# VectorE issues the scaling of unrouted rows, the next input's normalisation and its masks ahead of the picked queries

## Chip, cores and metric

The kernel runs on one core of one Trainium2 chip. The metric is the device time of one execution in microseconds. The kernel before takes 2032.89 us, the median of three runs (2032.77 to 2033.28).

## What is computed

Two layers follow each other on 128 samples of 64 nodes with 384 features: a graph attention with a mask, then an encoder layer with a router. Cut to what matters:

```python
x = x + gnn(layernorm(x), adj)        # q, k, masked softmaxes, two products with x and g_x1
x = x + ffn(layernorm(x))

def ffn(hidden):                      # D = 384, 12 heads of 32, F = 1536
    normed = ln(hidden) * g1 + b1
    scores = sigmoid(normed @ Wr + br)
    idx = top_k(-scores, k=10 of 64)  # the routed ("picked") rows of each sample
    attn_out = softmax(q @ k.T / sqrt(32)) @ v @ Wo + bo
    pooled = sum(scores / sum(scores) * normed)
    mix_out = (normed + scores * pooled) @ Wm + bm
    h = hidden + where(picked, attn_out, mix_out)
    return h + gelu(ln(h) @ W1 + bf1) @ W2 + bf2
```

Only the picked rows use attention, so their queries alone are computed. All other rows take `mix_out`.

## The kernel before

The 8192 rows are worked off in 16 groups of 512 rows (8 samples, 4 tiles of 128 rows). The program has two stages. The first does graph attention and routed attention for all groups, the second the feed-forward part. Each engine has its own queue, written out by hand, and the queues meet through semaphores that count groups.

In the first stage a function `both(a, b, nxt)` writes one lap for each engine. In a lap three groups are worked on at once: group `a` in graph attention, group `b` = a - 1 in the routed attention, and `nxt` = a + 1, whose input is normalised. There are 15 laps: one by hand, 13 in a loop, and a last one (`both(15, 14, None)`) that has no next input. An opening for group 0 stands ahead of them, and a closing for the attention of group 15 behind them. The second stage begins behind the closing.

The steps of a lap that matter here:

- TensorE: `gather` and `pooled_rows(b)` (L1261, L1268), `first_g(a)` in four parts of nine matmuls (L1138 on `w3t`), `picked_queries(b)` (L1283, into bank 4) behind the third of them, then after the fourth `attn_logits(b)` (L1292, 48 short passes of 64 columns, which wait for `q_taken`), `ng(a)` (L1212), `prob_t(b)` (L1300, waits for `prob_ready`), `values(b, (3,))`, `second_g(a)`.
- VectorE: `x_stats(nxt)` (L663 to L675) ends in `var_ready`; `queries(b)` (L877) takes the picked queries out of the bank, adds the bias, writes `q_blk` and signals `q_taken`, having waited for `q_mm`; `unrouted(b)` (L866) scales the mixed rows by the unrouted flag and adds `hid`, having waited for `pool_mm`; `x_rows(nxt)` (L682) writes the normalised rows `xn`, having waited for `rstd_ready`; `masks(nxt)` (L701 to L710) makes the masks and the prior's logits from `adj_in`; `logits(b)` (L887, L888) waits for `lg_mm` of TensorE; `probabilities(b)` (L894 to L896) waits for ScalarE's exponential and signals `prob_ready`.
- GpSimd: two additions of `g_sb` to `xg` (L384), each of which waits for a tile that ScalarE took (`g_taken`), then `rstd(nxt)` (L371), which computes the reciprocal root for `x_rows` and signals `rstd_ready`, then the other two additions.

```python
                    def both(a, b, nxt):            # GpSimd
                        if a is not None:
                            add_g(a, (0, 1))
                        if nxt is not None:
                            rstd(nxt)
                        if a is not None:
                            add_g(a, (2, 3))
                            rstd_twice(a)
```

Of the kernel before, what the change touches and what calls it, by code (L numbers as in the profile page):

```python
# [67 lines left out]
def program(nc, x, adj, gW1, gb1, gW2, gb2, gW3, gb3, gW4, gb4, g1, b1, g2, b2, Wr, br, Wq, bq, Wk, bk,  # L68
# [12 lines left out]
    with ExitStack() as ctx:  # L81
# [165 lines left out]
        with ExitStack() as c1:  # L247
# [20 lines left out]
            def sm(i):  # L268
                return small[:, i, :]
# [20 lines left out]
            with nc.Block() as block:  # L290
# [347 lines left out]
                def _(dve):  # L638
# [7 lines left out]
                    def stepper(name, g, per, first):  # L646

                        if first:
                            count[name] = 0

                        def step(ins):
                            count[name] += 1
                            ins.then_inc(q[name], 1)
                            dve.wait_ge(q[name], g * per + count[name])
                        return step

                    def wide(a):

                        return a.unsqueeze(2).to_broadcast([a.shape[0], T, L])
# [37 lines left out]
                    def masks(g):  # L697

                        step = stepper("norm_step", g, NORM_STEPS, False)
                        dve.wait_ge(q["adj_loaded"], g * 16 + 16)  # L700
                        nc.vector.tensor_scalar(keep[:, 0, :, :], adj_in[:, :, :], 0, None, ALU.not_equal)  # L701
                        nc.vector.tensor_scalar(keep[:, 1, :, :], adj_in[:, :, :], 1, None, ALU.not_equal)
                        nc.vector.tensor_scalar(neg[:, 0, :, :], adj_in[:, :, :], 0, NEG, ALU.is_equal, ALU.mult)
                        step(nc.vector.tensor_scalar(neg[:, 1, :, :], adj_in[:, :, :], 1, NEG, ALU.is_equal, ALU.mult))

                        nc.vector.scalar_tensor_tensor(out=prior[:, :, :], in0=adj_in[:, :, :], scalar=6.0, in1=neg[:, 0, :, :],
                                                       op0=ALU.mult, op1=ALU.add).then_inc(q["adj_read"], 1)
                        dve.wait_ge(q["adj_read"], g + 1)
                        step(nc.vector.tensor_reduce(sm(ROW_MAX), prior[:, :, :], AX.X, ALU.max))
                        nc.vector.tensor_tensor(prior[:, :, :], prior[:, :, :], wide(sm(ROW_MAX)), ALU.subtract)\  # L710
                            .then_inc(q["logits_ready"], 1)

                    def lows(banks, part, hi_sem, lo_sem, g, cs=range(C)):

                        for c in cs:
                            dve.wait_ge(q[hi_sem], g * 3 + c + 1)
                            nc.vector.tensor_tensor(part[1][:, c, :], bank[banks[c]][:, :], part[0][:, c, :], ALU.subtract)\  # L717
                                .then_inc(q[lo_sem], 1)
# [23 lines left out]
                    def x_and_bias(g):  # L742
                        dve.wait_ge(q["x_loaded"], g * 16 + 16)
                        nc.vector.tensor_tensor(xg[:, :, :], x_in[:, :, :], g_bias[:, :].unsqueeze(1).to_broadcast([P, T, D]),
                                                ALU.add).then_inc(q["xg_ready"], 1)
# [57 lines left out]
                    def normalise_twice(g):  # L803
                        dve.wait_ge(q["rstd1_ready"], g + 1)
                        nc.vector.tensor_tensor(sm(BOTH_RSTD), sm(X1_RSTD), sm(HID_RSTD), ALU.mult).then_inc(q["both_ready"], 1)
                        dve.wait_ge(q["both_ready"], g + 1)

                        for t in range(T):
                            nc.vector.tensor_scalar(nh[:, t, :], x1[:, t, :], mvh[:, t, 0:1], small[:, BOTH_RSTD, t:t + 1],
                                                    ALU.subtract, ALU.mult).then_inc(q["nh_ready"], 1)  # L810
                        for t in range(T):
                            ins = nc.vector.tensor_scalar(hid[:, t, :], x1[:, t, :], mvh[:, t, 0:1], small[:, X1_RSTD, t:t + 1],
                                                          ALU.subtract, ALU.mult)
                        ins.then_inc(q["hid_ready"], 1)

                    def scores(g):

                        step = stepper("attn_step", g, ATTN_STEPS, True)
                        dve.wait_ge(q["z_exp"], g + 1)  # L820
                        step(nc.vector.tensor_scalar(sm(SCORE), sm(EXP_Z), 1.0, None, ALU.add))
                        step(nc.vector.reciprocal(sm(SCORE), sm(SCORE)))
                        nc.vector.tensor_tensor(diag, node.unsqueeze(1).to_broadcast([P, T, L]), wide(sm(SCORE)), ALU.mult)\
                            .then_inc(q["score_diag"], 1)
# [44 lines left out]
                    def queries(g):  # L869

                        dve.wait_ge(q["q_mm"], g + 1)
                        qp = bank[4][:, 0:C * GB * K].rearrange("p (c b k) -> p b c k", c=C, b=GB)

                        blk = q_blk[:, :, :, :, :, :].rearrange("p b c a h k -> p b (c a) h k")
                        for h in range(HC):
                            r = slice(h * DH, (h + 1) * DH)
                            ins = nc.vector.tensor_tensor(blk[r, :, 0:C * C:C + 1, h, :], qp[r, :, :, :],  # L877
                                                          bqT[r, :].unsqueeze(1).unsqueeze(3).to_broadcast([DH, GB, C, K]), ALU.add)
                        ins.then_inc(q["q_taken"], 1)
# [41 lines left out]
                    def both(a, b, nxt):  # L921
                        if b is not None:
                            normalise_twice(b)
                        if b is not None:
                            lows((4, 5, 6), NHT, "nht_hi", "nht_lo", b)
                        if a is not None:
                            att_logits(a)
                            x_and_bias(a)
                            att_product(a)
                        if b is not None:  # L930
                            scores(b)
                        if a is not None:
                            att_blocks(a)
                        if b is not None:
                            picks(b)
                        if a is not None:
                            lows((1, 2, 3), XT, "y_hi", "y_lo", a)
                        if nxt is not None:
                            x_stats(nxt)
                        if b is not None:  # L940
                            queries(b)
                            unrouted(b)
                        if nxt is not None:
                            x_rows(nxt)
                            masks(nxt)
                        if b is not None:
                            logits(b)
                            probabilities(b)
                        if a is not None:
                            lows((0, 1, 2), TT, "ng_hi", "ng_lo", a)  # L950
                        if nxt is not None:
                            shared_logit(nxt)
                        if a is not None:
                            x1_take(a, (0, 1))
                            x1_stats_open(a, 0)
                            x1_stats_open(a, 1)
                        if b is not None:
                            pv_take(b)
                        if a is not None:
                            x1_take(a, (2,))  # L960
                            x1_stats_open(a, 2)
                        if b is not None:
                            row_take(b)
                        if nxt is not None:
                            xt_lo(nxt, (0,))
                        if a is not None:
                            x1_take(a, (3,))
                        if nxt is not None:
                            xt_lo(nxt, (1, 2))
                        if a is not None:  # L970
                            x1_stats(a)
                        if b is not None:
                            merge(b)
# [102 lines left out]
                    def opening():  # L1076
# [48 lines left out]
                        shared_logit(1)  # L1125

                    over_groups(dve, opening, both, closing)

                @block.tensor
# [601 lines left out]
```

## Time and profile before

| what | value |
|---|---|
| median of three runs | 2032.89 us |
| the profiled execution: its own time | 2033.25 us |
| the profiled execution: span from first to last instruction | 2031.4 us |
| mean granted TensorE clock | 0.975 |
| TensorE busy / weight loads | 1947.3 us (96%) / 1731.9 us (85%) |
| VectorE / ScalarE / GpSimd busy | 1264.0 / 561.0 / 134.1 us |

The first stage reaches from about 125 us (first lap) to about 1110 us (end of the last lap), the closing to about 1195 us, and the second stage from there to the end. Busy shares are of the whole span.
### The profile page before, as it was taken

What the parts mean: (1) busy time and instruction counts of PE and PEld (TensorE: products, weight loads), DVE (VectorE), ACT (ScalarE), POOL (GpSimd) and SP (SyncE); (2) the same over time, 40 slices, a digit from 0 to 9 for tenths busy, and PEclk for the clock granted to TensorE, in tenths of its full rate; (3) what the DMA queues carried; (4) which work ended last, traced back from release to release, by engine and by line L of the source; (5) the groups of instructions that cost most, each with busy time, mean ns of one, the idle gap of its engine ahead of it and who ended that gap; (6) DMA issues with size and microseconds to landing.
All of it is one profiled execution on the core that took longest, in us unless ns stands there. A gap on an engine that the chain in (4) does not pass through costs nothing. (4 is left out here: it accounts for less than half of the span.)

```text
span 2031.4 us, 31890 instructions
## 1 busy us (share of the span) xinstructions
PE 1947.3 (96%) x12036; PEld 1731.9 (85%) x12036; DVE 1264.0 (62%) x3048; ACT 561.0 (28%) x1062; POOL 134.1 (7%) x132
## 2 busy tenths in 40 slices
PE   7899999999999999999998969999999999999999
PEld 5788888888888888888887859999999999999998
DVE  4877877787778777878786354444444444444443
ACT  3333333333333333333332221111111111111111
POOL 2101010101010101010101000000000000000000
PEclk9999999999999999999999769999999999999999
DMA  4101100110011011101100311111111111111110
GB/s 130 35 19 50 50 31 18 49 49 31 18 49 49 18 32 49 49 2 47 49 32 26 125 53 45 39 41 37 44 45 46 46 46 46 46 46 40 43 42 31
DMA packets 68786, 88.59 MB, mean 44 GB/s; under 512 B 14051, under 2 KB 68326, under 8 KB 68742
## 3 DMA queue, kind: packets, MB, share of 16 engines
q1 hardware_dynamic: 67058, 87.64, 12.9%
q0 software_dynamic: 336, 0.14, 0.1%
q8 instruction: 29, 0.48, 0.1%
q10 hardware_dynamic: 1348, 0.21, 0.1%
q14 instruction: 15, 0.12, 0.0%
HBM read 50.24 MB, written 37.75 MB: 43 GB/s over the span
## 5 line engine op out<-in xcount | busy, mean ns | idle before, releaser
L1682 PE MATMUL bank<-w2s,hid 128*128 128x384 f32 x2304 | 439.8, 339 | 0.0
L1682 PEld LDWEIGHTS bank<-w2s,hid 128*128 128x128 f32 x2304 | 406.4, 188 | 14.0 <-DVE hid L1607 0.5
L1605 DVE CAST hid<-kT 128x512 fp32r<-128x512 f32 x192 | 82.2, 428 | 432.8 <-ACT kT L1580 432.8
L1580 ACT ACTIVATE kT<-bank,hb 128x512 f32<-128x512 f32 x192 | 132.3, 689 | 668.8 <-PE bank L1670 668.8
L1670 PE MATMUL bank<-nht,w1s 128*128 128x512 f32 x864 | 217.3, 396 | 0.0
L1670 PEld LDWEIGHTS bank<-nht,w1s 128*128 128x128 f32 x864 | 161.8, 189 | 29.9
L1670 PE MATMUL bank<-wk,w1s 128*128 128x512 f32 x576 | 149.4, 394 | 0.0
L1607 DVE TENSOR_TENSOR hid<-kT,hid 128x512 fp32r<-128x512 f32 x192 | 132.9, 692 | 6.6
L1138 PE MATMUL bank<-wv,nht 128*128 128x384 f32 x576 | 129.0, 374 | 0.0
L1670 PEld LDWEIGHTS bank<-wk,w1s 128*128 128x128 f32 x576 | 106.7, 188 | 17.2
L1138 PE MATMUL bank<-w3t,xt 128*128 128x384 f32 x576 | 115.2, 344 | 0.1
L1138 PE MATMUL bank<-w4t,tt 128*128 128x384 f32 x576 | 112.1, 343 | 0.7 <-DVE tt L717 0.7
L1138 PEld LDWEIGHTS bank<-wv,nht 128*128 128x128 f32 x576 | 109.7, 209 | 0.8
L1138 PE MATMUL bank<-wmr,nht 128*128 128x386 f32 x576 | 107.5, 345 | 0.0
L1138 PEld LDWEIGHTS bank<-w3t,xt 128*128 128x128 f32 x576 | 98.5, 188 | 10.1 <-issue 9.4
L1138 PEld LDWEIGHTS bank<-wmr,nht 128*128 128x128 f32 x576 | 102.4, 191 | 1.4 <-DVE nht L717 0.4
L1138 PE MATMUL bank<-xt,wa 128*128 128x512 f32 x432 | 103.2, 394 | 0.4 <-DVE xt L723 0.3
L1138 PE MATMUL bank<-nht,wk 128*128 128x512 f32 x432 | 103.2, 395 | 0.0
L1138 PEld LDWEIGHTS bank<-w4t,tt 128*128 128x128 f32 x576 | 100.9, 191 | 1.8 <-DVE tt L717 0.9
L1138 PEld LDWEIGHTS bank<-xt,wa 128*128 128x128 f32 x432 | 79.7, 188 | 25.1 <-issue 8.1
L384 POOL TENSOR_TENSOR xg<-xg,g_sb 128x384 f32<-128x384 f32 x64 | 64.3, 1005 | 534.9 <-ACT g_sb L458 534.9
L1138 PEld LDWEIGHTS bank<-nht,wk 128*128 128x128 f32 x432 | 81.0, 188 | 18.0
(263 smaller groups left out, 2769.5 us busy)
## 6 DMA issues: line engine op xcount, KB each, us to landing
x_in<-in_x SPq DMA_DIRECT2D x16, 768.0 KB, 4.7
x_scratch<-x SPq DMA_DIRECT2D x16, 768.0 KB, 5.0
h_scratch<-y_sb SPq DMA_DIRECT2D x16, 768.0 KB, 3.6
hid<-h_scratch SPq DMA_DIRECT2D x16, 768.0 KB, 4.5
x<-x_scratch SPq DMA_DIRECT2D x16, 768.0 KB, 6.2
out<-y_sb SPq DMA_DIRECT2D x16, 768.0 KB, 3.6
raw_w<-in_L_gnn_W SPq DMA_DIRECT2D x4, 576.0 KB, 9.4
w_raw<-in_L_ffn_W SPq DMA_DIRECT2D x1, 2304.0 KB
```

The costliest lines, as they stand in the source:

```text
L384: nc.gpsimd.tensor_tensor(xg[:, t, :], xg[:, t, :], g_sb[:, t, :], ALU.add).then_inc(q["g_added"], 1)
L1138: mm = nc.tensor.matmul(out, lhs[a][c], rhs[b][c], start=(c == 0 and i == 0), stop=(c == C - 1 and i == 2))
L1580: nc.scalar.activation(hid_f[:, m % R3, :], bank[4 + m % 2][:, :], ACT.Gelu, bias=hb[:, m:m + 1]).then_inc(mlp["gelu_done"], 1)
L1605: nc.vector.tensor_copy(HID[0][:, m % R3, :], hid_f[:, m % R3, :]).then_inc(mlp["h_hi"], 1)
L1607: nc.vector.tensor_tensor(HID[1][:, m % R3, :], hid_f[:, m % R3, :], HID[0][:, m % R3, :], ALU.subtract)\
L1670: mm = nc.tensor.matmul(bank[4 + m % 2][:, :], W1S[a][:, c, m * P:(m + 1) * P], NT2B[odd][b][c], start=(c == 0 and i == 0), stop=(c == C - ...
L1682: mm = nc.tensor.matmul(bank[t][:, 0:D], HID[a][:, k % R3, ts], W2S[b][:, k, :], start=(k == 0 and i == 0), stop=(k == FC - 1 and i == 2))
```

## The change

In VectorE's lap, `queries(b)` is moved behind `unrouted(b)`, `x_rows(nxt)` and `masks(nxt)`. Nothing is added or removed, the closing keeps its order, and the other engines' queues keep theirs.

```diff
                         if nxt is not None:
                             x_stats(nxt)
                         if b is not None:
-                            queries(b)
                             unrouted(b)
                         if nxt is not None:
                             x_rows(nxt)
                             masks(nxt)
+                        if b is not None:
+                            queries(b)
                         if b is not None:
                             logits(b)
                             probabilities(b)
```

The first place is VectorE's queue in a lap that has a next input (14 of the 15 laps; this is the first one). L663 to L675 belong to `x_stats`, L877 is `queries`, L866 `unrouted`, L682 `x_rows`, L701 to L710 `masks`, L887 `logits`. Before:

```order
L675 TENSOR_SCALAR small<-mv 128x4
L877 TENSOR_TENSOR q_blk<-bank,cols 32x8x3x10 x4
L866 SCALAR_TENSOR_TENSOR y_sb<-y_sb,small,hid 128x384 x4
L682 TENSOR_SCALAR xn<-x_in,mv,small 128x384 x4
L701 TENSOR_SCALAR keep<-adj_in 128x256
L702 TENSOR_SCALAR keep<-adj_in 128x256
L703 TENSOR_SCALAR neg<-adj_in 128x256
L704 TENSOR_SCALAR neg<-adj_in 128x256
L706 SCALAR_TENSOR_TENSOR prior<-adj_in,neg 128x256
L709 TENSOR_REDUCE small<-prior 128x4
L710 TENSOR_TENSOR prior<-prior,small 128x256
L887 TENSOR_REDUCE small<-bank 120x8
```

The same place in the changed kernel:

```order
L675 TENSOR_SCALAR small<-mv 128x4
L866 SCALAR_TENSOR_TENSOR y_sb<-y_sb,small,hid 128x384 x4
L682 TENSOR_SCALAR xn<-x_in,mv,small 128x384 x4
L701 TENSOR_SCALAR keep<-adj_in 128x256
L702 TENSOR_SCALAR keep<-adj_in 128x256
L703 TENSOR_SCALAR neg<-adj_in 128x256
L704 TENSOR_SCALAR neg<-adj_in 128x256
L706 SCALAR_TENSOR_TENSOR prior<-adj_in,neg 128x256
L709 TENSOR_REDUCE small<-prior 128x4
L710 TENSOR_TENSOR prior<-prior,small 128x256
L877 TENSOR_TENSOR q_blk<-bank,cols 32x8x3x10 x4
L887 TENSOR_REDUCE small<-bank 120x8
```

The four instructions of L877, on which TensorE's `attn_logits` waits, moved behind fifteen others, of which the four of L682 wait for GpSimd.

The second place is the last lap, which has no next input, as a piece of the difference:

```order
 L717 TENSOR_TENSOR xt<-bank,xt 128x512 x3
+L866 SCALAR_TENSOR_TENSOR y_sb<-y_sb,small,hid 128x384 x4
 L877 TENSOR_TENSOR q_blk<-bank,cols 32x8x3x10 x4
-L866 SCALAR_TENSOR_TENSOR y_sb<-y_sb,small,hid 128x384 x4
 L887 TENSOR_REDUCE small<-bank 120x8
```

There only `unrouted` stands ahead of `queries`.

## Rows read from the trace of the kernel before

**Rows 1.** The page, busy times of the engines and the granted clock in 40 slices.

```profile
PE 1947.3 (96%) x12036; PEld 1731.9 (85%) x12036; DVE 1264.0 (62%) x3048; ACT 561.0 (28%) x1062; POOL 134.1 (7%) x132
...
PEclk9999999999999999999999769999999999999999
```

**Rows 2.** Waits of PE, 120 to 1110 us: who waited for whom, total, times, longest.

```profile
PE bank L1300 <- DVE kT L896: 36.6, 15, 2.5
```

**Rows 3.** Timeline of one lap: start us, us, instructions, [idle before <-what ended it].

```profile
599.52 0.83 PE L1268 MATMUL bank<-y_sb,pool_w 128*32 128x384 f32 x8
...
605.80 1.81 PE L1138 MATMUL bank<-w3t,xt 128*128 128x384 f32 x9
606.04 1.65 DVE L877 TENSOR_TENSOR q_blk<-bank,cols 32x240 f32<-32x240 f32 x4 [6.38 <-PE bank L1283]
...
607.73 2.95 DVE L866 SCALAR_TENSOR_TENSOR y_sb<-y_sb,small,hid 128x384 f32<-128x384 f32 x4
...
607.75 5.25 PE L1292 MATMUL bank<-kT,q_blk 128*120 128x64 f32 x48
...
610.60 1.64 DVE L682 TENSOR_SCALAR xn<-x_in,mv,small 128x384 f32<-128x384 f32 x4
...
612.84 2.90 PE L1212 MATMUL bank<-NT,g_sb 128*128 128x128 f32 x24
...
614.45 0.69 DVE L887 TENSOR_REDUCE small<-bank 120x8 f32<-120x512 f32 x1
...
618.27 1.06 PE L1300 MATMUL bank<-cst,kT 120*128 120x120 f32 x4 [2.53 <-DVE kT L896]
```

**Rows 4.** Timeline of the last lap, VectorE behind `attn_logits` of PE.

```profile
1085.65 5.25 PE L1292 MATMUL bank<-kT,q_blk 128*120 128x64 f32 x48
...
1090.94 0.69 DVE L887 TENSOR_REDUCE small<-bank 120x8 f32<-120x512 f32 x1 [2.36 <-PE bank L1292]
```

**Rows 5.** Timeline of GpSimd in the lap of rows 3.

```profile
603.42 1.00 POOL L384 TENSOR_TENSOR xg<-xg,g_sb 128x384 f32<-128x384 f32 x1 [2.90 <-ACT g_sb L458]
604.38 1.02 POOL L371 TENSOR_TENSOR small<-small,singles 128x4 f32<-128x4 f32 x1
605.38 1.00 POOL L384 TENSOR_TENSOR xg<-xg,g_sb 128x384 f32<-128x384 f32 x1
...
608.21 1.00 POOL L384 TENSOR_TENSOR xg<-xg,g_sb 128x384 f32<-128x384 f32 x1 [1.83 <-ACT g_sb L458]
```

**Rows 6.** Timeline of the opening: L682 behind GpSimd's L371, and beside its additions.

```profile
18.90 1.04 POOL L371 TENSOR_TENSOR small<-small,singles 128x4 f32<-128x4 f32 x1 [7.15 <-DVE small L675]
...
19.98 1.65 DVE L682 TENSOR_SCALAR xn<-x_in,mv,small 128x384 f32<-128x384 f32 x4 [1.23 <-POOL small L371]
...
71.84 2.13 POOL L384 TENSOR_TENSOR xg<-xg,g_sb 128x384 f32<-128x384 f32 x2
...
73.04 2.32 DVE L682 TENSOR_SCALAR xn<-x_in,mv,small 128x384 f32<-128x384 f32 x4
```

**Rows 7.** One line's instructions (L866): shortest, median, longest ns; and the closing's four.

```profile
L866 DVE SCALAR_TENSOR_TENSOR y_sb<-y_sb,small,hid x64: 605/614/1359, 128.2 to 1156.0; 128x384 f32<-128x384 f32 x64
...
1154.43 2.21 DVE L866 SCALAR_TENSOR_TENSOR y_sb<-y_sb,small,hid 128x384 f32<-128x384 f32 x4
```

**Rows 8.** Two laps as stretches: length, PE busy (instructions), granted clock, DMA share, GB/s.

```profile
606.04:674.80 68.76, 66.09 (x475) 0.98 0.11 36
674.80:742.21 67.41, 64.74 (x475) 1.00 0.11 37
```

**Rows 9.** PE in the closing (timeline), and a stretch within L1292 with its clock.

```profile
1154.45 9.86 PE L1292 MATMUL bank<-kT,q_blk 128*120 128x64 f32 x48 [1.75 <-DVE q_blk L877]
...
1157.00:1160.00 3.00, 3.00 (x17) 0.50 0.69 201
```

**Rows 10.** Transposes of 128 columns at the lower clock, and in a usual lap.

```profile
1113.51 3.26 PE L1228 MATMUL bank<-cst,nh 128*128 128x128 f32 x12 [4.40 <-DVE nh L809]
...
641.43 1.60 PE L1228 MATMUL bank<-cst,nh 128*128 128x128 f32 x12
```

## Prediction

> **What bounds the kernel.** I read the page first. TensorE is busy 96% of the span and VectorE 62% [rows 1], so VectorE's time is worth something only where TensorE waits for it. The waits of TensorE in the first stage name one such place: `prob_t` waits for `probabilities`, 36.6 us in 15 laps [rows 2], 2.53 us in all but the last. A lap's timeline shows why [rows 3]. VectorE stands idle for 6.38 us until the picked queries are there, then issues `queries`, `unrouted`, `x_rows` and `masks`. TensorE is done with `attn_logits` at 607.75 + 5.25 = 613.00, but `logits` begins only at 614.45, since VectorE is still at the masks. In the last lap, which has no `x_rows` and no masks, `logits` begins 0.04 us after `attn_logits` ends [rows 4]. A third view is needed, the granted clock by lap [rows 8]: a lap is 67.41 us long at clock 1.00, but 68.76 us at 0.98. Of the 14 laps with a next input nine read 0.98 (68.76 to 68.99 us) and five 1.00 (67.40 or 67.41 us). In the former the clock is at its lower level, 1.2 GHz, for a few microseconds just after the 2.53 us of idle. Such a spell costs about 1.5 us.
>
> **The change, part by part.** Nothing is added, so all cost is in order. I count from 606.04, where `queries` begins in the lap shown. TensorE's time points, relative to it: `pooled_rows` ends at -5.69, the fourth `first_g` at 1.57, `attn_logits` runs 1.71 to 6.96, `ng` from 6.80 to 9.70, `prob_t` begins at 12.23 [rows 3].
>
> *`unrouted` ahead.* It needs `pool_mm`, hence starts at about -5.6. Its four instructions take 2.95 us in the lap but 2.21 in the closing, and the longest of one is 1359 ns beside a median of 614 [rows 7]: in each lap one of them is held for 0.74 us while GpSimd adds [rows 3, 5]. At the new place GpSimd's first addition is over, and it ends at about -3.4.
>
> *`x_rows` ahead.* This is the step that I expect to spoil the change. It waits for `rstd`, and GpSimd's L371 runs at 604.38 to 605.40, back to back behind the second addition [rows 5], so it ends at -0.64. Its queue is not changed. In the opening L682 starts 0.04 us after L371 ends [rows 6]. So VectorE waits again, from -3.4 to -0.6, and with `queries` queued behind it. Four instructions take 1.64 us [rows 3]. GpSimd's third addition begins at the same moment [rows 5]; where L682 ran beside two additions in the opening it took 2.32 us [rows 6]. I take that: end at 1.7.
>
> *`masks` ahead.* From the end of `x_rows` (612.24) to the start of `logits` (614.45) are 2.2 us [rows 3]. GpSimd's fourth addition begins at 2.17 [rows 5], in their midst, and I add one such hold, 0.7 us, where the bounds are 0 and 0.75: end at 4.6.
>
> *`queries` behind.* Another 1.65 us: end at 6.3 instead of 1.65. So `attn_logits` starts at about 6.4 instead of 1.71, and TensorE is idle from 1.57 to 6.4, some 4.8 us in one piece. Without the two holds it would start at 5.0, after 3.4 us of idle.
>
> *The clock behind that idle.* At 2.53 us of idle the clock fell in nine laps of 14 [rows 8], so at 3.4 to 4.8 us I expect it in all. What then runs is `attn_logits`, and the closing shows that pair: behind an idle of 1.75 us its 48 passes took 9.86 us, twice their 5.25, and with TensorE busy for 3.00 of 3.00 us the clock still reads 0.50 [rows 3, 9]. Its short passes did not bring the clock back there. So `attn_logits` ends at 6.4 + 9.9 = 16.3 (upper level: 11.7). The Trainium skill ("TensorE: Matmul & The Clock Gate", Part 1, What's actually happening) says that the array is throttled by default and activity releases it; by that rule back-to-back passes would bring the clock back, and the time would be that of the first rival. The row of the closing speaks against it, and I go by the row.
>
> *`logits` to `prob_t`.* `logits` now starts when `attn_logits` ends, and from its start to `prob_t` it is 618.27 - 614.45 = 3.82 us [rows 3]: ready at 20.2.
>
> *`ng`.* It runs in the meantime, 2.90 us at the upper level. 128-column transposes took 3.26 us at the lower level beside 1.60 [rows 10], so at most 5.8 us: TensorE is free between 19.2 and 22.1, and `prob_t` begins between 20.2 and 22.1. I take the middle, 21.1, since denser work should bring the clock back part of the way.
>
> *Sum.* `prob_t` begins at 21.1 instead of 12.23, 8.9 us later. Everything of the lap behind it on TensorE follows it, and the next lap too, as no wait is left to take it up: ScalarE and VectorE wait for TensorE there. 14 laps give 124.6 us. Off go the nine spells that were paid before, 13.5 us, since little idle is left ahead of `prob_t`. The last lap gains and loses nothing: `unrouted` fits into the idle, `queries` starts when it did, and `logits` waited for TensorE already [rows 4]. The net is +111 us against the profiled execution's own 2033.25 us, hence **2144 us**; that execution is 0.36 us over the median, which is nothing here.
>
> Hidden at no cost: the earlier `xn` and `adj_read` bring no load forward, since SP's load of x waits for `xg_ready` as well, which comes later in the next lap. `y_sb` is scaled earlier, and nobody waits for it before `merge`. GpSimd's additions may be held by VectorE in turn, by less than 1 us, and `x1_take` needs them over 10 us later.
>
> Bounds of this case: without the two holds 1.4 us less in each lap, 2124 us. If the clock falls only halfway through `attn_logits`, 2.3 us less again, 2092 us. If all of `ng` is slow (1.0 more) and the nine matmuls behind it at twice their 1.81 us [rows 3] as well (1.8 more), 39 us more, 2183 us.
>
> **Rivals.**
>
> *The clock recovers soon* (or falls late). TensorE stalls as above, but the lower level lasts no longer than now. `prob_t` comes at 5.0 + 5.25 + 3.86 = 14.1 without the holds, or at 15.5 with them: 1.9 to 3.3 us late. A spell in 14 laps instead of nine adds 5 x 1.5 = 7.5 us. That gives +34 to +54, 2067 to 2087 us. For it speaks that the spells of the laps before cost 1.5 us only [rows 8], but behind them comes long matmul work, not L1292. Against it speaks the closing [rows 9].
>
> *Faster: `rstd` is not late.* If `rstd_ready` came by -3.4, VectorE would work through its 6.38 us of idle. `unrouted` (2.2), `x_rows` (1.64), `masks` (2.2) and `queries` (1.65) from -5.6 end at 2.1, or 2.8 with a hold. TensorE would lose 0.5 to 1.2 us ahead of `attn_logits`, `logits` would follow it at 7.5 to 8.2 instead of 8.41, and `prob_t` would gain 0.2 to 0.9 us. The idle would be split into two short pieces, and the nine spells would be gone, 13.5 us. In all 16 to 26 us less, about 2012 us. The decision lies at the moment at which L371 ends: from about -2.5 on, each microsecond that it is later is one that `queries` is later. GpSimd's rows put it at -0.64 [rows 5]. That they are rough is all that speaks for this rival.
>
> *No change.* The order on VectorE changes as the listing shows, so that the edit does nothing is excluded. A net of zero needs `rstd` some 1.5 us earlier than its row and no fall of the clock.
>
> **How the numbers follow.** I give the forecast 0.66, the rival with a soon recovering clock 0.26, faster 0.05, no change 0.03. Two executions of this kernel differ by less than 0.2% (4 us), and that is the bound for "same". Both likely cases are slower, hence 0.92. The range has to hold 0.8: it takes in the forecast's bounds up to 2183 and reaches down through the first rival to 2067.
>
> **What would show each step.** In the profile after: VectorE idle ahead of L682, put down to GpSimd's L371, some 2.8 us in each of 14 laps; TensorE's longest wait at L1292 for L877, 3.4 to 4.8 us in each, and the one at L1300 below 1 us; L1292 at 9 to 10 us for its 48 passes, with a granted clock of 0.50 in it; laps of some 76 us. L1292 at 5.25 us would make the first rival right. L682 starting right behind L866, and laps below 67.4 us, would make the forecast wrong in its main step.

## The result

The changed kernel takes 2129.53 us (median of four runs, 2126.96 to 2131.0) against 2033.09 us before: a ratio of 1.0466 over all runs, 95% interval 1.0445 to 1.0487 (the two medians alone give 1.0474). It is slower by 4.7%. The profiled execution took 2131.0 us with a span of 2129.1 us, against 2033.25 us before; the sums below are made between these two. The forecast was 2144 us with a range of 2067 to 2183.

The page of the changed kernel, busy times and granted clock, beside [rows 1]:

```profile
PE 2018.2 (95%) x12036; PEld 1805.1 (85%) x12036; DVE 1269.0 (60%) x3048; ACT 563.1 (26%) x1062; POOL 137.3 (6%) x132
...
PEclk8989988988988998898899968999999999999999
```

The instruction counts are the same, yet TensorE is busy 71 us longer, and the slices of the first stage that read 9 now read 8 again and again. The same work is done at a lower clock. The waits of TensorE in the first stage (who waited for whom, total, times, longest) say where it begins, beside [rows 2]:

```profile
PE bank L1293 <- DVE q_blk L877: 64.8, 14, 4.6
PE bank L1301 <- DVE kT L896: 1.1, 1, 1.1
```

The stretch is 120 to 1200 us here. The old wait ahead of `prob_t` is gone from all laps but the last. A new one stands ahead of `attn_logits` (L1293 in this kernel), 4.6 us in each of 14 laps. The timeline of one lap, beside [rows 3, 5]:

```profile
648.57 0.83 PE L1269 MATMUL bank<-y_sb,pool_w 128*32 128x384 f32 x8
...
649.58 2.21 DVE L866 SCALAR_TENSOR_TENSOR y_sb<-y_sb,small,hid 128x384 f32<-128x384 f32 x4 [0.87 <-PE bank L1269]
...
652.47 1.00 POOL L384 TENSOR_TENSOR xg<-xg,g_sb 128x384 f32<-128x384 f32 x1 [2.90 <-ACT g_sb L458]
...
653.43 1.02 POOL L371 TENSOR_TENSOR small<-small,singles 128x4 f32<-128x4 f32 x1
...
654.42 1.00 POOL L384 TENSOR_TENSOR xg<-xg,g_sb 128x384 f32<-128x384 f32 x1
654.69 2.13 DVE L682 TENSOR_SCALAR xn<-x_in,mv,small 128x384 f32<-128x384 f32 x4 [2.90 <-POOL small L371]
654.85 1.81 PE L1139 MATMUL bank<-w3t,xt 128*128 128x384 f32 x9
...
657.25 1.22 POOL L384 TENSOR_TENSOR xg<-xg,g_sb 128x384 f32<-128x384 f32 x1 [1.83 <-ACT g_sb L458]
...
657.66 1.10 DVE L706 SCALAR_TENSOR_TENSOR prior<-adj_in,neg 128x256 f32<-128x256 int32 x1
...
659.59 1.65 DVE L877 TENSOR_TENSOR q_blk<-bank,cols 32x240 f32<-32x240 f32 x4
661.29 9.86 PE L1293 MATMUL bank<-kT,q_blk 128*120 128x64 f32 x48 [4.63 <-DVE q_blk L877]
670.94 4.29 PE L1213 MATMUL bank<-NT,g_sb 128*128 128x128 f32 x24
671.19 0.69 DVE L887 TENSOR_REDUCE small<-bank 120x8 f32<-120x512 f32 x1 [9.95 <-PE bank L1293]
...
675.07 0.58 PE L1301 MATMUL bank<-cst,kT 120*128 120x120 f32 x4
```

Read it from `pooled_rows` on. `unrouted` is at work 0.18 us after it ends. Then VectorE waits 2.90 us for GpSimd's L371, which stands behind the second addition. `x_rows` is held once beside the third addition (2.13 us for 1.64), `masks` once beside the fourth (L706 at 1.10 us, where it takes 0.42 beside no addition). A hold means here that an instruction takes longer than its usual time while GpSimd adds. `queries`, whose input (the end of L1284 on TensorE) is there at 655.05, begins at 659.59. TensorE idles 4.63 us and then needs 9.86 us for the 48 passes that took 5.25. Stretches of TensorE (length, busy, granted clock, DMA) show two laps, a part of `attn_logits`, and the end of `ng` with what follows it, beside [rows 8, 9]:

```profile
584.46:659.59 75.13, 70.50 (x474) 0.91 0.10 33
659.59:734.70 75.11, 70.48 (x474) 0.91 0.10 33
...
663.00:669.00 6.00, 6.00 (x32) 0.50 0.00 0
...
674.20:676.00 1.80, 1.80 (x17) 1.00 0.00 0
```

All 14 laps look like this, 75.1 to 75.6 us long. From the end of `pooled_rows` in the first lap to its end in the last it is 1052.98 us, against 957.40 before: 95.6 of the 97.75 us. The other 2 us lie mostly in the opening (1.3). In the last lap `attn_logits` takes 5.25 us and `prob_t` waits 1.12 us as before.

Of GpSimd's holds, one line's instructions tell the same, beside [rows 7]: no `unrouted` instruction is held any more, the longest of 64 takes 620 ns.

```profile
L866 DVE SCALAR_TENSOR_TENSOR y_sb<-y_sb,small,hid x64: 611/614/620, 122.3 to 1254.8; 128x384 f32<-128x384 f32 x64
```

### The profile page after: what moved, and what is told of

It is laid out like the page before. It is cut to its first block and busy times, and to the rows that moved or that the text cites. A ratio compares the mean times of both kernels' runs of the same rounds, so it can differ in the third digit from the quotient of the medians.

```text
span 2129.1 us, 31890 instructions
## 1 busy us (share of the span) xinstructions
PE 2018.2 (95%) x12036; PEld 1805.1 (85%) x12036; DVE 1269.0 (60%) x3048; ACT 563.1 (26%) x1062; POOL 137.3 (6%) x132
## 5 line engine op out<-in xcount | busy, mean ns | idle before, releaser
L1293 PE MATMUL bank<-kT,q_blk 128*120 128x64 f32 x768 | 152.7, 399 | 66.7 <-DVE q_blk L877 66.6
L1293 PEld LDWEIGHTS bank<-kT,q_blk 128*120 128x120 f32 x768 | 149.7, 310 | 71.7 <-DVE q_blk L877 71.7
L1139 PE MATMUL bank<-wv,nht 128*128 128x384 f32 x576 | 118.4, 351 | 0.0
```

The source lines that it names most:

```text
L1139: mm = nc.tensor.matmul(out, lhs[a][c], rhs[b][c], start=(c == 0 and i == 0), stop=(c == C - 1 and i == 2))
L1293: mm = nc.tensor.matmul(bank[5][0:H * K, b * L:(b + 1) * L], q_blk[:, b, c, :, :, :].rearrange("p a h k -> p (a h k)"), kT[:, at:at + L], ...
```

## Experiments

Each was timed in three rounds beside the kernel before; ratios are to it. Its medians in the three batches were 2036.05, 2034.61 and 2037.87 us: single runs of it reached from 2032.2 to 2039.56, which is more than the 4 us (0.2%) that the prediction took for the scatter. An execution's opening holds spells (stretches at the lower clock) of varying length, and in the profiles at hand `pooled_rows` of the first lap ended between 120.4 and 127.5 us. So differences of up to 7 us between single runs are left unexplained below, and lap lengths decide.

### Which of the moved steps does the harm

**Only `unrouted` ahead.**

```diff
-                            queries(b)
                             unrouted(b)
+                            queries(b)
                         if nxt is not None:
                             x_rows(nxt)
                             masks(nxt)
```

> Only unrouted(b) ahead of queries(b); x_rows and masks stay behind. My theory: unrouted (2.2 us) fits into VectorE's 6.38 us of idle, queries starts when it did, and VectorE reaches logits ahead of the end of attn_logits, as in the last lap of the kernel before. prob_t comes 1.4 us earlier in each of 14 laps, TensorE's idle there falls from 2.53 to 1.1 us, and the nine spells at the lower clock (1.5 us each) go: 2033 - 20 - 13.5 = 2000 us, laps of 66.0 us, clock 1.00 in all. If the spells are not caused by that idle they stay: 2013 us.

Measured: 2000.05 us, ratio 0.9826 (0.9805 to 0.9847). Laps of 65.99 us at clock 1.00, all 14 alike; TensorE's only regular wait is the one ahead of `prob_t`:

```profile
655.91:721.90 65.99, 64.73 (x475) 1.00 0.12 38
```

```profile
PE bank L1302 <- DVE kT L896: 16.8, 15, 1.1
```

With 1.12 us of idle there instead of 2.53 none of the nine spells is left. This step of the change is a gain by itself.

**`unrouted` and `masks` ahead, `x_rows` behind.**

```diff
-                            queries(b)
                             unrouted(b)
                         if nxt is not None:
-                            x_rows(nxt)
                             masks(nxt)
+                        if b is not None:
+                            queries(b)
+                        if nxt is not None:
+                            x_rows(nxt)
```

> unrouted(b) and masks(nxt) ahead of queries(b), x_rows(nxt) behind. My theory: masks does not wait for GpSimd, ends by about -0.5 us, and queries starts when it did: 2000 us, as with unrouted alone. The rival that the sheer amount of work ahead of queries does the damage says that the masks' 2.2 us cost something: over 2010 us.

Measured: 1999.99 us, ratio 0.9824 (0.9804 to 0.9844), laps of 65.99 us. VectorE's rows show `masks` held once (L706 at 1.12 us) and still done 0.42 us before the picked queries are there:

```profile
592.25 1.12 DVE L706 SCALAR_TENSOR_TENSOR prior<-adj_in,neg 128x256 f32<-128x256 int32 x1
...
594.71 1.66 DVE L877 TENSOR_TENSOR q_blk<-bank,cols 32x240 f32<-32x240 f32 x4 [0.42 <-PE bank L1285]
```

The 2.2 us of masks ahead of `queries` do not hurt, as long as none of the work there waits.

**`unrouted` and `x_rows` ahead, `masks` behind.**

```diff
-                            queries(b)
                             unrouted(b)
                         if nxt is not None:
                             x_rows(nxt)
+                        if b is not None:
+                            queries(b)
+                        if nxt is not None:
                             masks(nxt)
```

> unrouted(b) and x_rows(nxt) ahead of queries(b), masks(nxt) behind. My theory: x_rows waits for rstd until -0.6 us, is held once by GpSimd and ends at 1.7, queries ends at 3.35 and attn_logits starts at 3.4: TensorE idles 1.85 us ahead of it. Without a fall of the clock prob_t would be 0.3 us late and the nine spells would be gone: 2024 us. With a fall in every lap L1293 takes 9 to 10 us and the time is about 2095 us. I expect falls in most laps, as behind the 1.75 us in the closing: 2080 us (2050 to 2100). The rival that the long idle of 4.6 us is needed for it says 2024 us.

Measured: 2062.1 us, ratio 1.0137 (1.0096 to 1.0177). The stall is the same in all 14 laps, 1.78 us, but the laps are of two kinds. In four `attn_logits` takes 5.25 us, in ten 7.6 to 9.8 us. One of each, as timeline (the line has another number in this kernel) and as stretch:

```profile
621.55 5.25 PE L1294 MATMUL bank<-kT,q_blk 128*120 128x64 f32 x48 [1.78 <-DVE q_blk L877]
...
689.19 9.73 PE L1294 MATMUL bank<-kT,q_blk 128*120 128x64 f32 x48 [1.78 <-DVE q_blk L877]
```

```profile
619.85:687.49 67.64, 64.73 (x474) 1.00 0.11 37
687.49:760.27 72.78, 71.01 (x474) 0.91 0.11 34
```

The median lies in the range that was expected and below its centre, since fewer laps than assumed fell in full. `x_rows` is the step that brings the harm in: 62 us against `unrouted` alone. Same program, same idle, 5.1 us between two laps: that is the price of the clock by itself.

Behind `x_rows` the masks are no longer free. From this kernel to the changed one only `masks` moves, TensorE's idle goes from 1.78 to 4.63 us, and the time from 2062.1 to 2129.53 us: 67 us for the same masks that cost nothing where `x_rows` stood behind `queries`.

### Is it GpSimd's late `rstd`

**`rstd` first.** The changed kernel, on GpSimd:

```diff
-                        if a is not None:
-                            add_g(a, (0, 1))
                         if nxt is not None:
                             rstd(nxt)
                         if a is not None:
+                            add_g(a, (0, 1))
                             add_g(a, (2, 3))
```

> The changed kernel, with GpSimd's rstd(nxt) ahead of its first two additions. My theory: x_rows no longer waits for GpSimd (2.9 us of wait in each of 14 laps goes), but GpSimd's additions now fall beside unrouted, x_rows and masks and hold VectorE up to three times by 0.7 us, so attn_logits starts some 2 us later than in the kernel before and TensorE idles 2.0 to 2.6 us ahead of it instead of 4.6. If idle of this length is already enough for the clock to fall ahead of the short passes, a lap keeps most of its loss: about 2090 us (2070 to 2115). The rival that the late rstd alone is the damage says: below the kernel before, 2012 to 2027 us, with L1293 at 5.25 us.

Measured: 2121.11 us, ratio 1.0422 (1.0401 to 1.0443), slower than expected and outside the range given. The wait for `rstd` is gone, but TensorE still idles 3.49 us. The lap in order of time:

```profile
637.68 1.01 POOL L371 TENSOR_TENSOR small<-small,singles 128x4 f32<-128x4 f32 x1 [28.73 <-DVE small L675]
...
638.47 2.96 DVE L866 SCALAR_TENSOR_TENSOR y_sb<-y_sb,small,hid 128x384 f32<-128x384 f32 x4 [0.87 <-PE bank L1269]
638.66 1.30 POOL L384 TENSOR_TENSOR xg<-xg,g_sb 128x384 f32<-128x384 f32 x1
...
641.36 3.21 DVE L682 TENSOR_SCALAR xn<-x_in,mv,small 128x384 f32<-128x384 f32 x4
641.36 1.00 POOL L384 TENSOR_TENSOR xg<-xg,g_sb 128x384 f32<-128x384 f32 x1 [1.40 <-ACT g_sb L458]
642.57 1.00 POOL L384 TENSOR_TENSOR xg<-xg,g_sb 128x384 f32<-128x384 f32 x1 [0.21 <-ACT g_sb L458]
...
646.15 0.99 POOL L384 TENSOR_TENSOR xg<-xg,g_sb 128x384 f32<-128x384 f32 x1 [2.58 <-ACT g_sb L458]
...
646.32 1.10 DVE L710 TENSOR_TENSOR prior<-prior,small 128x256 f32<-128x256 f32 x1
```

Each of GpSimd's four additions now falls beside a VectorE instruction: 0.75 us in `unrouted`, 1.56 in `x_rows` (two additions), 0.68 in `masks`, 3.0 us in all. My estimate missed one hold, and so TensorE's idle was 3.49 us, not 2.0 to 2.6. The rival that the late `rstd` alone is the damage (2012 to 2027 us) falls as well.

**`rstd` first and the additions late.** In addition, each addition waits until `queries` is through, wherever there is a group `b` (the calls in `both` pass `b is not None` for `late`, which this cut leaves out):

```diff
-                    def add_g(g, ts):
+                    def add_g(g, ts, late=True):
+                        if late:
+                            pool.wait_ge(q["q_taken"], g)
                         pool.wait_ge(q["xg_ready"], g + 1)
```

> The changed kernel with rstd(nxt) first on GpSimd, and GpSimd's four additions held back until queries(b) is through (one more wait, on q_taken), so that none runs beside unrouted, x_rows, masks or queries. My theory, that the late rstd and the holds beside GpSimd's additions are together what makes queries late: VectorE works through unrouted, x_rows, masks and queries without a gap, attn_logits starts some 0.6 us later than in the kernel before, prob_t 0.9 us earlier, no spell at the lower clock: laps of 66.5 us, 2007 us, faster than the kernel before with the very order of the change. The rival that the four steps are simply too long for the idle: 2090 us and more, as with rstd first alone.

Measured: 2006.62 us, ratio 0.9851 (0.9834 to 0.9867), laps of 66.34 us at clock 1.00. TensorE waits 0.49 us ahead of `attn_logits` and 1.12 us ahead of `prob_t`. VectorE goes through the four steps without a gap:

```profile
653.20 2.21 DVE L868 SCALAR_TENSOR_TENSOR y_sb<-y_sb,small,hid 128x384 f32<-128x384 f32 x4 [0.87 <-PE bank L1271]
655.32 1.65 DVE L684 TENSOR_SCALAR xn<-x_in,mv,small 128x384 f32<-128x384 f32 x4
...
659.07 1.65 DVE L879 TENSOR_TENSOR q_blk<-bank,cols 32x240 f32<-32x240 f32 x4
660.77 5.25 PE L1295 MATMUL bank<-kT,q_blk 128*120 128x64 f32 x48 [0.49 <-DVE q_blk L879]
660.96 3.85 POOL L386 TENSOR_TENSOR xg<-xg,g_sb 128x384 f32<-128x384 f32 x4 [7.54 <-ACT g_sb L460]
```

This is VectorE's order of the change, word for word, and it is faster than the kernel before. What spoils the change is GpSimd: `rstd` late in its queue, and its additions beside VectorE's steps. That the additions alone are moved away, with `rstd` still late, was not run. From the changed kernel's rows the idle would then be 4.63 - 0.49 - 0.68 = 3.46 us, an estimate, and at 3.1 and at 3.49 us the clock falls in all laps.

### Is it the idle that makes `attn_logits` slow

**Filled once, and not filled.** The changed kernel, on TensorE. In the one, `values(b, (3,))` is issued ahead of `attn_logits` and its nine matmuls are repeated (the line with `split`). The other lacks the repeat.

```diff
                         if b is not None:
+                            pe.wait_ge(q["sel_taken"], b + 1)
+                            split(bank[7][:, 0:D], cut(NHT, tile(3)), cut(WV, rows))
+                            values(b, (3,))
                             attn_logits(b)
...
                             prob_t(b)
-                            values(b, (3,))
```

> The changed kernel, with values(b, (3,)) moved on TensorE from behind prob_t to ahead of attn_logits, and its nine matmuls issued once more ahead of that (1.8 us of work in each lap whose result is written twice, so it adds nothing to the output). Both fall into the 4.6 us of idle ahead of attn_logits and leave 1.0 us of it. My theory, that the short passes of attn_logits are slow because the idle ahead of them lowered the clock: L1293 back to 5.25 us, granted clock 1.00, laps of 69.4 us instead of 75.1, 2050 us in spite of the added work. The rival that they are slow for another reason (weights, VectorE's or GpSimd's traffic at that moment): L1293 stays at 9.9 us, 2115 us.

> As the run before without the repeated nine matmuls: values(b, (3,)) ahead of attn_logits, 2.8 us of idle left. My theory: idle of 2.8 us still lowers the clock in most laps, so L1293 takes 9 to 10 us in them: laps of 73.8 us, 2112 us (2085 to 2120), slower than the kernel that does 1.8 us more work in each lap. The rival of another reason: the same time as the filled kernel, or 25 us less.

Measured: 2074.47 us, ratio 1.0204 (1.0175 to 1.0233), with the repeat, where 2050 was expected, and 2114.11 us, ratio 1.0374 (1.0352 to 1.0397), without, where 2112 was. The kernel that issues nine useless matmuls more in each lap is 40 us faster. With 3.1 us of idle all 14 laps have the lower clock in `attn_logits`. The 18 matmuls leave 1.54 us, not 1.0 as I had worked out, and seven laps of 14 are at 5.25 us, the other seven at 7.7 to 9.3 us:

```profile
560.63:629.97 69.34, 66.68 (x484) 1.00 0.11 36
699.31:771.99 72.68, 71.14 (x484) 0.93 0.10 34
```

In these seven slow laps the clock does not fall in the idle. It falls 0.9 to 2.6 us after `attn_logits` has begun, with TensorE busy. In the second of the two laps above the passes begin at 701.01:

```profile
701.00:702.50 1.50, 1.49 (x14) 1.00 0.00 0
...
703.00:706.00 3.00, 3.00 (x17) 0.50 0.00 0
```

**Filled twice.** One more repeat of the same nine, 27 matmuls in all.

> As the filled kernel with the nine matmuls repeated twice (27 matmuls, some 5 us, ahead of attn_logits), which leaves no idle there. The filled kernel left 1.65 us and kept 7 of 14 laps at the lower clock. My theory: no spell in any of the 14 laps, L1293 at 5.25 us, laps of 69.5 us, 2052 us: 20 us less than the filled kernel with yet more work in it. The rival: 2074 us plus some us for the added work.

Measured: 2053.61 us, ratio 1.0082 (1.0065 to 1.0098). No idle is left ahead of `attn_logits`, and all 14 laps are at 69.2 to 69.4 us and 5.25 us for it:

```profile
616.55:685.88 69.33, 68.21 (x493) 1.00 0.11 36
```

```profile
605.50 0.83 PE L1269 MATMUL bank<-y_sb,pool_w 128*32 128x384 f32 x8
...
618.25 5.25 PE L1293 MATMUL bank<-kT,q_blk 128*120 128x64 f32 x48
...
627.36 0.63 PE L1301 MATMUL bank<-cst,kT 120*128 120x120 f32 x4 [1.12 <-DVE kT L896]
```

VectorE's and GpSimd's queues are those of the changed kernel here, and `queries` is as late as there. What differs is that TensorE works where it was idle. So the slow passes are the clock's doing, and without the idle the clock does not fall. Whether the idle is the whole cause is not shown: in the slow laps of the filled-once kernel the fall came within the short passes, so these may have a part in it.

**Dense work behind the same idle.** The 18 matmuls stand between the wait for `queries` and `attn_logits`:

```diff
                         if b is not None:
+                            pe.wait_ge(q["q_taken"], b + 1)
+                            pe.wait_ge(q["sel_taken"], b + 1)
+                            split(bank[7][:, 0:D], cut(NHT, tile(3)), cut(WV, rows))
+                            values(b, (3,))
                             attn_logits(b)
...
                             prob_t(b)
-                            values(b, (3,))
```

> The changed kernel with values(b, (3,)) and a repeat of its nine matmuls between the wait for queries and attn_logits: the same 4.6 us of idle, but 3.7 us of 384-column matmuls behind it ahead of the short passes (the repeat adds nothing to the output). My theory, that the short passes do not bring the clock back and denser work does: the clock comes back during or soon behind the 18 matmuls, which take up to 7 us, and L1293 takes 5.3 to 8 us instead of 9.9; the spells last 7 to 10 us instead of 13.7. Laps of about 75 us, 2130 us (2105 to 2150), no gain, since the added matmuls stand on the path. The rival that spells last 13.7 us whatever follows: L1293 at 9.9 us still, laps over 78 us.

Measured: 2134.44 us, ratio 1.0470 (1.0449 to 1.0491). The idle is 4.63 us as in the changed kernel. The 18 matmuls begin at the lower clock, and the 48 short passes behind them take 5.15 us at the upper one:

```profile
662.53 6.04 PE L1139 MATMUL bank<-wv,nht 128*128 128x384 f32 x18 [4.63 <-DVE q_blk L877]
668.40 5.15 PE L1293 MATMUL bank<-kT,q_blk 128*120 128x64 f32 x48
```

```profile
663.00:666.00 3.00, 3.00 (x11) 0.50 0.00 0
...
668.50:673.50 5.00, 5.00 (x50) 1.00 0.00 0
```

A steady lap reads a granted clock of 0.95, the changed kernel's 0.91, so about half the time at the lower level is gone. It does not pay, since the 18 matmuls stand on the path. What follows the idle decides how long the spell lasts. The two kinds of matmul differ in more than their length, and what it is about the short passes was not tried.

### Versions that beat both

**`values` ahead of `prob_t`, in the kernel before.**

```diff
                         if b is not None:
-                            prob_t(b)
                             values(b, (3,))
+                            prob_t(b)
```

> The kernel before (VectorE's order unchanged) with values(b, (3,)) ahead of prob_t on TensorE. It fills 1.8 of the 2.53 us of idle ahead of prob_t. My theory: 0.7 us of idle left, no spell at the lower clock: 14 x 1.6 and 13.5 us less, 1997 us.

Measured: 2007.39 us (2002.56 to 2009.28), ratio 0.9852 (0.9831 to 0.9872), laps of 66.1 to 66.3 us at clock 1.00, 0.4 us longer than worked out. The spells are gone. The profiled execution took 2009.28 us. Of its 12 us over the expectation, some 6 are its longer opening (its first `queries` begins at 132.5 us instead of 126.5) and some 6 are in the laps, where 0.96 us of idle is left ahead of `prob_t` and not 0.7.

**Both: `unrouted` alone ahead, and `values` ahead of `prob_t`.**

> unrouted(b) alone ahead of queries(b), and values(b, (3,)) ahead of prob_t. My theory: prob_ready comes at 10.8 us of lap time, TensorE is with the values until 11.5, no idle is left ahead of prob_t: laps of 64.9 us, 1985 us, faster than either edit alone.

Measured: 1986.79 us (1986.08 to 1988.36), ratio 0.9761 (0.9744 to 0.9778): the fastest here, 142.7 us below the changed kernel. A lap is TensorE's own work and hardly anything else, 64.69 of 64.83 us:

```profile
645.10:709.93 64.83, 64.69 (x475) 1.00 0.12 38
```

## Why the prediction was right, and where its numbers were off

- **`unrouted` fits.** Right: 2.21 us, and no hold.
- **`x_rows` waits for GpSimd.** Right, 2.90 us where 2.8 was said. Counted from the end of `pooled_rows` it begins at 5.3 us, and 5.1 was forecast [rows 3, 5].
- **One hold in `x_rows`, one in `masks`.** Right in number. The first cost 0.5 us instead of 0.7, and `x_rows` began 0.2 us later than forecast, so it ended where it was put.
- **TensorE's idle.** 4.63 us where 4.8 was said.
- **The clock falls in all 14 laps, and `attn_logits` takes twice its time.** Right, 9.4 us in the first lap and 9.8 or 9.9 in the others. By the rule of the Trainium skill ("TensorE: Matmul & The Clock Gate", Part 1, What's actually happening) activity brings the clock back. In the changed kernel's trace TensorE was busy with these passes for 6.00 of 6.00 us at 0.50, and with the denser matmuls behind the same idle the clock did come back. So the trace agrees with the rule for those, and not for the 48 short passes.
- **`prob_t` at 21.1.** This is the mis-sized term. Counted from the same zero, 5.69 us behind the end of `pooled_rows`, it begins at 20.0 in the steady laps and at 20.5 in the first two. `ng` took 4.3 us in the steady laps, and 21.1, the middle of the range, had left 4.9 for it. The clock comes back within `ng`, and early enough that `probabilities` and `ng` are ready nearly together. With the 0.2 us by which the idle was shorter, this makes 1.1 us a lap, 15 us of the sum: 2144 - 15 = 2129. The profiled execution took 2131.0 us; the 2 us between are those outside the laps.
- **The nine spells of before.** 13.5 us were taken off, and no second spell follows ahead of `prob_t`. Right. That they belong to the 2.53 us of idle was only read from two kinds of lap; that they vanish with 1.12 us of it and with the values in it has now been shown.
- **The rival that the clock recovers soon** is out by the changed kernel's rows. **The faster rival** was priced too well: an early `rstd` alone gives 2121 us, because GpSimd's additions then hold VectorE four times, not once. With them out of the way the order gives 2006.6 us, near the 2012 that the rival had.

What the clock cost can be read from the filled-twice kernel. Counted from the end of `pooled_rows`, `attn_logits` begins at 11.9 us in it and in the changed kernel alike, but `prob_t` begins at 21.0 us in it, at 25.7 in the changed kernel, and at 17.9 in the kernel before. So the clock costs 4.6 us in a steady lap (67 us in 14 laps, since the first ones lose more), and the lateness itself 3.1 us (43 us). Less the 13.7 us of the nine spells of before (957.40 - 14 x 67.41), that makes 96 us, and 95.6 were measured. The two kinds of lap with `x_rows` ahead are 5.1 us apart, which is near.

What stays open: in which laps an idle of 1.54 or 1.78 us lowers the clock. Idles of these two lengths did in 17 laps of 28 and did not in 11, as the 2.53 us of the kernel before did in nine of 14. It was not tried what decides it. Nor was it tried what GpSimd and VectorE contend for. The rows show that an instruction of L866, L682, L706 or L710 is held by 0.5 to 0.8 us beside an addition, while L877, which reads from a bank, kept its 1.65 us beside one.

## What to carry to other kernels

Before work is moved ahead of a step that another engine waits for, look at what the moved work waits for itself, and in which queue that is produced: here 2.2 us of masks were free by themselves, and 1.6 us of `x_rows` cost 62 us, since its input stood third in GpSimd's queue. Once something waits, every step behind it counts in full: behind `x_rows` the same masks cost 67 us. An idle of TensorE costs more than its length when the clock falls with it, and here most when short passes followed; put work that is ready and needed anyway into the idle. Behind the idle it shortened the spell, but 18 matmuls there, nine of them useless, did not pay. And once the clock plays a part, count laps by kind instead of averaging them.

## What was not expected of the hardware

Being busy did not bring the clock back here: with 48 passes of 64 columns TensorE was busy for 9.86 us at 0.50, while with 384-column matmuls at the same place the clock was back within 6.0 us. The clock also fell while TensorE was busy with these short passes, up to 2.6 us after an idle of 1.54 us. Useless matmuls paid: nine more in each lap took 40 us off, and another nine 21 us more. And with an idle of 4.63 us in each lap the steady laps become equal, 75.09 to 75.14 us, each at a granted clock of 0.91, where the kernel before switched between laps of 67.4 and 68.9 us.
